# A four-layer graph network on one core: chunk 2 in place of chunk 1 goes by a one-hot matrix, and the node stage is a deeper pipeline in another order, with three output steps on GpSimd

## The diff under test

1. **Chunks.** `FIRST_CHOSEN` begins with 2, and `CHOSEN` is 0 and `FIRST_CHOSEN`: chunk 1 gets no one-hot matrix, chunk 2 does, in layer 0 too. Both lists of layers 1 to 3 have 31 chunks, as before; layer 0 has 30 in place of 29. There are 31 matrices as before. That of chunk 2 is built whole during chunk 0 (`parts_built_in`), for which ACT runs `find_lanes` behind the exponentials of chunk 0; nothing is built in slot 52.
2. **Node stage, order.** PE, ACT and DVE go through another order with the steps of a group further apart: DVE's product comes after the addition to h and not right behind its reciprocal; L1162/L1165 (now L1246/L1254) belong to group i-2, the addition to h (L1235) to i-4, the scaling into `zn` (L1221) to i-6. There are 13 passes, and 15 in the last layer. The small tiles of variances and roots get a buffer for each group, and waits are added where a buffer of two is used again.
3. **Last layer, engines.** Bias (before: DVE L1208), centring (DVE L1219) and the final scaling (before: ACT L816, one instruction a tile; now one a group) are GpSimd instructions of a whole group.

```diff
-FIRST_CHOSEN = [c for c in range(NCH) if (c % 2 == 0 or c % 8 == 5) and 4 <= c <= 48]
-CHOSEN = [c for c in range(NCH) if c < 2 or (c % 2 == 0 or c % 8 == 5) and 4 <= c <= 48]
-BUILD_SLOT = {0: 50, 1: 52}
+FIRST_CHOSEN = [c for c in range(NCH) if (c % 2 == 0 or c % 8 == 5) and 2 <= c <= 48]
+CHOSEN = [0] + FIRST_CHOSEN
+BUILD_SLOT = {0: 50}
...
+def parts_built_in(c):
+    built = [(bank_built_for(c + 2), 1), (bank_built_for(c + 3), 0)]
+    if c == 0:
+        built = [(bank_built_for(2), 0)] + built
+    return [(n, part) for n, part in built if n is not None]
...
+            last = LAYERS - 1
+
+            def shift_last(i):
+                t, n = GROUPS[i]
+                z = zn[(last * NG + i) % 2][:, 0:n, :]
+                pool.wait_ge(zn_ready, last * (NG - 1) + i + 1)
+                nc.gpsimd.tensor_tensor(z, z, lnb[:, last:last + 1, :].broadcast_to([P, n, F]), ALU.add).then_inc(z_shifted, 1)
+
+            def centre_y(i):
+                t, n = GROUPS[i]
+                pool.wait_ge(mean3_ready, i + 1)
+                nc.gpsimd.tensor_tensor(yn[i % 2][:, 0:n, :], zn[(last * NG + i) % 2][:, 0:n, :],
+                                        mean3[i][:, 0:n].unsqueeze(2).broadcast_to([P, n, F]), ALU.subtract).then_inc(y_ready, 1)
+
+            def scale_y(i):
+                t, n = GROUPS[i]
+                pool.wait_ge(rstd3_ready, i + 1)
+                nc.gpsimd.tensor_tensor(x_sb[:, t:t + n, :], yn[i % 2][:, 0:n, :],
+                                        rstd3[i][:, 0:n].unsqueeze(2).broadcast_to([P, n, F]), ALU.mult).then_inc(fin_ready, 1)
+
+            for i in range(NG + 2):
+                if 1 <= i <= NG:
+                    if i >= 3:
+                        pool.wait_ge(fin_ready, i - 2)
+                    centre_y(i - 1)
+                if i < NG:
+                    shift_last(i)
+                if 2 <= i:
+                    scale_y(i - 2)
...
                     add_rows(layer, c)
-                    if c == 0 and 1 in chosen(layer):
-                        add_by_one_hot(layer, 1, 0)
...
-                turn_z(layer * NG, 0, GROUPS[0][1])
-                for i in range(NG + 1):
+                for i in range(NG + 4):
                     q = layer * NG + i
-                    if i + 1 < NG:
-                        turn_z(q + 1, i + 1, GROUPS[i + 1][1])
+                    if 3 <= i < NG + 3:
+                        turn_hid(q - 3, i - 3, GROUPS[i - 3][1])
+                    if 4 <= i:
+                        convolve(q - 4, i - 4, GROUPS[i - 4][1], layer)
+                    if i < NG:
+                        turn_z(q, i, GROUPS[i][1])
+                    if 1 <= i <= NG:
+                        hidden(q - 1, i - 1, GROUPS[i - 1][1], layer)
                     if i < NG:
                         turn_in(q, GROUPS[i][1])
-                    if i >= 1:
-                        turn_hid(q - 1, i - 1, GROUPS[i - 1][1])
-                    if i < NG:
-                        hidden(q, i, GROUPS[i][1], layer)
-                    if i >= 1:
-                        convolve(q - 1, i - 1, GROUPS[i - 1][1], layer)
...
                     exponents(layer, c)
+                    if layer == 0 and c == 0:
+                        find_lanes(bank_built_for(2))
...
-                for i in range(NG + 4):
+                final = layer == LAYERS - 1
+                for i in range(NG + 8 if final else NG + 5):
...
+                    if 5 <= i < NG + 5:
+                        square_h(q - 5, i - 5, *GROUPS[i - 5])
+                    if 3 <= i < NG + 3:
+                        copy_hid(q - 3, GROUPS[i - 3][1], layer)
```

More of the change, by code:

```diff
@@ L139 @@
 assert sum(WIDTHS) == COLS and NCH % SLOTS == 0 and NCH % 2 == 0 and NT % GB == 0 and SUB * P == NB1H * BANK_COLS
-assert all(tiles(c) == KT for c in BANKS) and min(BANK_SLOTS) >= 4 and SKIP < BANK // P
+assert all(tiles(c) == KT for c in BANKS) and min(BANK_SLOTS) >= 2 and SKIP < BANK // P
 def gnn_kernel(nc, x_nodes, x_t, dst_stream, src_tiles, src_banks, attr_t, enc_node_w, enc_node_b, enc_edge_w, enc_edge_b,
@@ L448, in _ @@
                     if layer == 0:
-                        for part in (1, 0):
-                            n = bank_built_for(c + 2 + (part == 0))
-                            if n is not None:
-                                store_part(n, part)
+                        for n, part in parts_built_in(c):
+                            store_part(n, part)
                         n = bank_built_for(c + 2)
@@ L837, in _ @@
                             k = c if part == 1 or c == 0 else c + 1
-                            if k in CHOSEN and k != 1 and CHOSEN.index(k) + HOT_SLOTS < len(CHOSEN):
+                            if k in CHOSEN and CHOSEN.index(k) + HOT_SLOTS < len(CHOSEN):
                                 load_part(layer, CHOSEN.index(k) + HOT_SLOTS, part)
-                        if c == 1:
-                            for part in range(len(PARTS)):
-                                load_part(layer, CHOSEN.index(1) + HOT_SLOTS, part)
                     n = bank_built_for(c + 3)
@@ new lines, in nodes @@
+                        ns.mark(v.reciprocal(agg_parts[:, t:t + n, :, 0, :], agg_parts[:, t:t + n, :, 0, :]))
+                        inverted = ns.n
+                    if 6 <= i < NG + 6:
+                        j, z_at = i - 6, (q - 6) % 2
+                        t6, n6 = GROUPS[j]
+                        dve.wait_ge(sd2_ready, q - 5)
+                        ns.link(v.reciprocal(rstd2[j][:, 0:n6], sd2[j][:, 0:n6]))
+                    if final and 7 <= i < NG + 7:
+                        n7 = GROUPS[i - 7][1]
+                        dve.wait_ge(node_step, summed)
+                        v.tensor_scalar(mean3[i - 7][:, 0:n7], mean3[i - 7][:, 0:n7], 1.0 / F, None, ALU.mult).then_inc(mean3_ready, 1)
@@ new lines, in nodes @@
+                    if 6 <= i < NG + 6:
+                        z = zn[z_at][:, 0:n6, :]
+                        if final and 2 <= j:
+                            dve.wait_ge(y_ready, j - 1)
+                        elif 2 <= j:
+                            dve.wait_ge(z_ready, layer * (NG - 1) + j - 1)
+                        for k in range(n6):
+                            ins = v.scalar_tensor_tensor(out=zn[z_at][:, k, :], in0=h_sb[:, t6 + k, :], scalar=rstd2[j][:, k:k + 1],
+                                                         in1=lng[:, layer, :], op0=ALU.mult, op1=ALU.mult)
+                            if not final and j == NG - 1:
+                                ns.mark(ins)
+                        if final or j < NG - 1:
+                            ins.then_inc(zn_ready, 1)
@@ new lines, in nodes @@
+                    if final and 8 <= i:
+                        n8 = GROUPS[i - 8][1]
+                        dve.wait_ge(sd3_ready, i - 7)
+                        v.reciprocal(rstd3[i - 8][:, 0:n8], sd3[i - 8][:, 0:n8]).then_inc(rstd3_ready, 1)
+                    if 2 <= i < NG + 2:
+                        if q >= 4:
+                            dve.wait_ge(hid_t, q - 3)
+                        v.tensor_tensor(hid[r][:, 0:m, :], hid_bank[r][:, 0:m * HID].rearrange("p (k e) -> p k e", k=m),
+                                        rstd1[i - 2][:, 0:m].unsqueeze(2).broadcast_to([P, m, HID]), ALU.mult).then_inc(hid_ready, 1)
@@ new lines, in nodes @@
+                    if final and 6 <= i < NG + 6:
+                        if j == 0:
+                            dve.wait_ge(nodes_landed, 16)
+                        dve.wait_ge(z_shifted, layer * (NG - 1) + j + 1)
+                        for k in range(n6):
+                            ns.mark(v.scalar_tensor_tensor(out=zn[z_at][:, k, :], in0=zn[z_at][:, k, :], scalar=0.0, in1=x_sb[:, t6 + k, :],
+                                                           op0=ALU.max, op1=ALU.add, accum_out=mean3[j][:, k:k + 1]))
+                        summed = ns.n
@@ L1234, in _ @@
                     if layer == 0:
-                        if bank_built_for(c + 2) is not None:
-                            build_part(bank_built_for(c + 2), 1)
-                        if bank_built_for(c + 3) is not None:
-                            build_part(bank_built_for(c + 3), 0)
+                        for n, part in parts_built_in(c):
+                            build_part(n, part)
                         if c == PREP_CHUNKS[-1] + 1:
```

129 lines of the change are left out of this document (47 added, 82 removed).

## What the kernel has to compute

```python
def _genconv(h, edge_attr, src, dst, w1, b1, g1, bb1, w2, b2, t):
    msg = relu(h[src] + edge_attr) + 1e-7
    m = msg * t
    ex = exp(m - segment_max(m, dst)[dst])
    alpha = ex / (segment_sum(ex, dst)[dst] + 1e-16)
    agg = segment_sum(msg * alpha, dst)
    z = relu(layernorm((h + agg) @ w1 + b1, g1, bb1))
    return z @ w2 + b2

h = x @ enc_node_w + enc_node_b                 # 3125 nodes x 64
e = edge_attr @ enc_edge_w + enc_edge_b         # 103125 edges x 64
h = _genconv(h, e, ...layer 0...)
for i in range(1, 4):
    h = h + _genconv(relu(layernorm(h)), e, ...layer i...)
y = relu(layernorm(h))
return layernorm(x + y)
```

## The kernel as it stood

| | us |
|---|---|
| median of 3 runs | 3391.94 (3390.1 to 3404.55) |
| the profiled execution's own time | 3384.12 |
| its span | 3382.3 |

### One profiled run, no edit

One profiled execution on the slowest core, in us unless ns is written; L12 is line 12 of the kernel. 1 busy time (PEld: TensorE's weight loads), 2 busy tenths in 40 slices (PEclk: granted clock), 3 DMA queues, 4 the chain that ended last, 5 costly groups with the idle time before them and its releaser, 6 DMA issues.

```text
span 3382.3 us, 55124 instructions
## 1 busy us (share of the span) xinstructions
PE 2694.6 (80%) x21852; PEld 1357.2 (40%) x21852; DVE 2799.7 (83%) x2658; ACT 1671.7 (49%) x2288; POOL 2361.9 (70%) x2446
## 2 busy tenths in 40 slices
PE   2778878878189889988759899889947988899854
PEld 1334434434054444444334444444424444444423
DVE  6899999999748888888876888988885888788895
ACT  2566664455334454444544444544453445444555
POOL 5777777676267777777657777777756777777761
PEclk9989888999579999988859999999967999999975
DMA  5999999999839999999857999999965999999981
GB/s 148 271 295 308 305 294 282 294 276 295 222 125 280 287 292 304 303 288 285 213 145 237 301 297 292 288 293 305 264 164 180 282 295 291 286 299 291 285 196 27
DMA packets 1047267, 878.27 MB, mean 260 GB/s; under 512 B 911066, under 2 KB 937183, under 8 KB 1015200
## 3 DMA queue, kind: packets, MB, share of 16 engines
q1 hardware_dynamic: 940912, 478.76, 54.9%
q10 hardware_dynamic: 28960, 305.28, 24.3%
q0 software_dynamic: 77136, 90.71, 10.5%
HBM read 555.79 MB, written 318.70 MB: 259 GB/s over the span
## 4 chain that ended last, share of the span: by engine, by line
DVE 28%; PE 24%; SPq 15%; POOL 10%; issue 9%; DMA 9%; ACT 5%; DVEq 0%; POOLq 0%; ACTq 0%
PE X L608 19%; SPq L387 10%; POOL gath L520 9%; DMA keep<-keep_dram 7%; DVE decay L972 6%; DVE state_all L1003 6%; DVE rows_all L958 4%; SPq L377 4%; DVE X L977 3%; DVE state_all L987 3%; PE X L589 2%; ACT X L728 2%; ACT msg L726 1%; DVE one_hot L1074 1%; PE X L618 1%
## 5 line engine op out<-in xcount | busy, mean ns | idle before, releaser
L520 POOL DMA_INDIRECT gath<-z_table,idx x2248 | 2186.2, 973 | 796.8 <-issue 695.5
L608 PE MATMUL X<-one_hot,z_parts 128*64 128x512 fp8e5 x11550 | 1355.0, 397 | 137.8 <-DVE one_hot L1074 111.5
L608 PEld LDWEIGHTS X<-one_hot,z_parts 128*64 128x64 bf16 x11550 | 667.4, 115 | 864.4 <-issue 158.9
L608 PE MATMUL X<-between,z_parts 128*64 128x512 fp8e5 x6750 | 768.9, 388 | 0.9 <-DMA between<-one_hot_dram 0.8
L738 ACT ACTIVATE decay<-X 128x1024 f32<-128x1024 f32 (+2 forms) x216 | 209.1, 968 | 971.9 <-DVE X L977 954.7
L608 PEld LDWEIGHTS X<-between,z_parts 128*64 128x64 bf16 x6750 | 382.6, 112 | 396.1 <-issue 78.0
L589 PE MATMUL X<-attr,enc_edge 64*64 64x512 f32 (+1 forms) x1648 | 271.8, 710 | 307.1 <-DVE state_all L1003 298.6
L958 DVE STREAM_TRANSPOSE rows_all<-state_all 128x1024 f32<-128x1024 f32 (+3 forms) x432 | 505.7, 1171 | 11.6 <-DMA rows_table<-rows_all 4.1
L987 DVE TENSOR_TENSOR_SCAN state_all<-decay,state_all,X 128x1024 f32<-128x1024 f32 (+2 forms) x216 | 468.1, 2167 | 20.0 <-ACT X L743 20.0
L972 DVE TENSOR_TENSOR_SCAN decay<-X,decay 128x1023 f32<-128x1023 f32 (+2 forms) x216 | 477.2, 2209 | 7.7
L1003 DVE TENSOR_TENSOR_SCAN state_all<-decay,state_all,X 128x1024 f32<-128x1024 f32 (+2 forms) x216 | 467.9, 2166 | 0.0
(11 more groups left out here) (179 smaller groups left out, 1279.5 us busy)
## 6 DMA issues: line engine op xcount, KB each, us to landing
rows_table<-rows_all SPq DMA_DIRECT2D x784, 256.0 KB
attr<-attr_t SPq DMA_DIRECT2D x196, 512.0 KB
one_hot<-one_hot_dram ACTq DMA_DIRECT2D x48, 1920.0 KB
between<-one_hot_dram ACTq DMA_DIRECT2D x45, 1920.0 KB
one_hot<-one_hot_dram ACTq DMA_DIRECT2D x48, 1280.0 KB
one_hot_dram<-one_hot SPq DMA_DIRECT2D x31, 1920.0 KB
between<-one_hot_dram ACTq DMA_DIRECT2D x45, 1280.0 KB
one_hot_dram<-one_hot SPq DMA_DIRECT2D x31, 1280.0 KB
```

The costliest lines, as they stand in the source:

```text
L520: pool.indirect_dma_start(out=gath[s][:, n * F:(n + 1) * F], out_offset=None, in_=z_table, in_offset=bass.IndirectOffsetOnAxis(ap=idx[:, c ...
L608: last = nc.tensor.matmul(x[h * F:(h + 1) * F, BANK:CH], z_parts[:, i * GB + k, third, :], bank[:, k, i, h * BANK:(h + 1) * BANK], start=F ...
```

## On the chip

Run time went down by 1.8%.

| | before | changed |
|---|---|---|
| median of 10 runs, us | 3390.04 | 3325.71 (3322.05 to 3339.54) |
| profiled execution: own time, span, us | 3384.12, 3382.3 | 3342.14, 3340.3 |

The ratio is 0.9815, with an interval of 0.9795 to 0.9835: 1.9% faster, 63 us. 3330 was forecast, 3304 to 3358 was the range. The runs of the changed kernel lie in two heaps, near 3323 and near 3338, and its profiled execution is from the upper one; the trace of before is from the lower end of its runs.

The account below looks back on a forecast made before the run. Edge stages were bound by a nearly full engine, layer heads by POOL's gathers, node stages by hand-overs between engines. Terms of -5.6 - 9 - 0 - 3 - 8 - 8 - 28 = -61.6 us gave 3330 us, range 3304 to 3358.

Parts of the forecast that it names:

- Node stage last (-28): Last layer's node stage: 74.5 us falls to 46.5 with steps a pass apart; bounds -20 and -35.
- POOL's steps are hidden: Last node stage: POOL's 21 group steps at 0.68 us, 14.3 us in 46, are hidden.
- POOL and DVE wait for each other: Rival, last stage: POOL's 21 steps alternate with DVE's two-input instructions, 14.3 us more, 3344 us; chance 0.05.
- One of the signs named for a wrong forecast: Node stages: the forecast is wrong if granted clock moves by more than 0.1 there.
- Node stages of layers 1 and 2 (-8 each): Layers 1 and 2: node stages of 46.1 us fall to 38 each; bounds -4 and -14.
- the first rival: Clock rises in node stages: layers 1 and 2 -13 each, last -34, layer 0 -5; 3312 us; chance 0.10.
- the same formula: Node stages of layers 1 and 2: 42.5 us at half clock and 31.4 at full, weighted by clock: 39, taken as 38.
- Node stage of layer 0 (-3): Layer 0's node stage: less DVE queue before the reciprocal, +1.5 us behind it, nearly 3 less; bounds 0 and -6.7.
- Late building (-5.6): Layer 0's tail: one matrix fewer built late saves DVE 5.6 us; bounds -5.4 and -5.6.
- Head of layer 0 (-9): Layer 0's head: chunk 2 needs 8 gathers fewer, 10 us of POOL, of which 9 us gained; bounds 0 and -10.
- Chunks in layers 1 to 3 (0): Layers 1 to 3: gathers only change order, PE waits at chunk 11 anyway, 0 us; bounds 0 and -3 a layer.
- One price among the rivals: Slower-through-POOL rival, last stage 25 + 21x long at x us a step: 3402 us at x = 5; chance 0.04.

Follow-up runs that it names:

- chunks_only: The kernel before with only the chunks' part of the change, its node stage as before: 0.13% or 4 us faster, interval up to 1.0003.
- node_only: The changed kernel without the chunks' part, so only the node stage is new: 0.9852 of the kernel before, 50 us faster.
- all_three: Changed kernel, last layer's three steps back on DVE/ACT, chunk 2's first matmuls behind chunk 1's transposes in layer 0, chunks 0 and 1 for layers 1-3: 1.0142, 3436.3 us.
- out3_back: Changed kernel with the last layer's bias and centring on DVE and final scaling on ACT again, new order kept: 0.9817 of the kernel before.

## Looking back

### Why the prediction was right, step by step

The sum was 61.6 us, and measured were 63 us (0.9815), on two other chips 52 and 62. The mechanism of its largest terms, the order of the node stages, was right. Its terms were less good than its total, and that the two agree within 2 us is luck.

- **Node stage last (-28): right in its length, wrong in its end.** 46.1 us measured, 46.5 forecast, but the 4.7 us more behind POOL's last instruction were not in the sum: -23.7. The way to 46.5 was partly luck. PE took 32 us (3290 to 3322) where 36.8 at half clock stood in the sum, as its clock rose to 0.65 (0.71 in these 32 us), and what follows its last matmul at 3322 was 11.4 us, not 7.5. That POOL's steps are hidden held (0.51 to 0.73 us each, as taken from the earlier trace rows); that DVE loses 5.6 us of work did not, as 4.1 came back. The prediction went by POOL's bias in the earlier trace rows; the stretch is in DVE's rows. The rival "POOL and DVE wait for each other" was real as a mechanism and too dear in price (4.1 of DVE's time, not 14.3 of the stage). One of the signs named for a wrong forecast came true here: the granted clock moved by more than 0.1, from 0.54 to 0.65.
- **Node stages of layers 1 and 2 (-8 each): right mechanism, too small.** 35.4 us in place of 38. The clock rose to 0.72, a part of the first rival; with 44% at full speed the same formula gives 0.56 x 42.5 + 0.44 x 31.4 = 37.6; the other 2 us are not explained.
- **Node stage of layer 0 (-3): right in its size, and only in part for its reason.** 3.7 us in the first pair of profiles. The new order gave 2.0 of them (3.4 less of queue, 1.4 more behind the reciprocal; forecast were 4.0 and 1.5). The other 1.7 came with POOL's earlier rows. They belong to the chunks: `chunks_only`, with the old order, has POOL's last `add_tiny` 52.2 us after the last running maximum, and `node_only`, with the new one, at 54.9.
- **Late building (-5.6): right**: 5.5 us between chunk 48 and the end, in ten profiles.
- **Head of layer 0 (-9): wrong, by nearly all of it.** Chunk 1 (forecast 81) and chunk 3 (114.2) came at 80.3 and 113.4, chunk 5 (146.5) at 148.7. The step that failed is "from there to chunk 11, which waits for gathers, the gain lies between 6.4 and 10". It took the gathers of the chain for the limit of that stretch. They were the last to arrive, but right behind them came the stores of the matrices on full DMA engines, PE's wait for the building, and then DVE. The DMA shares of 0.98 and 1.00 stood in the earlier trace rows, and the sum used only the engines' figures beside them. Of the matrix of chunk 2 the sum counted the building and the matmuls, and not the 4 MB of loads and stores that come with it in the head. 0.8 us remained at chunk 48, within the spread.
- **Chunks in layers 1 to 3 (0): not contradicted.** With the swap PE waits for gathers at chunks 1 and 3 of each layer, 3.4 to 8.9 us in the first two profiles of the changed kernel, and 0 to 2.3 us in those of `node_only`, `all_three` and before. In the whole layers most of that is given back: 2217.6 us on average over nine profiles with the swap, 2214.5 over four without, `all_three` among them. 3 us in three layers are less than the spread of either set (2208 to 2227, and 2212 to 2217), so no cost or gain of the swap is shown here. That PE waits for gathers at chunk 11 in any case held in part: it does so in layers 1 and 2 of the changed kernel (2.1 and 2.5 us) and not in layer 3, and in `out3_back` in none of the three. DVE's maximum of chunk 11 starts 182.8 us after layer 1's first gather and started 182.1 us after it before.

The terms as measured, -0.8 - 5.5 - 3.7 - 10.7 - 10.7 - 23.7 + 3, make -52. The head was too high by 8, the last stage by 4 and layers 1 to 3 by 3, and layers 1 and 2 too low by 5; together they missed by 10. The 52 agree with 0.9847 and not with 0.9815, whose interval ends at 0.9835; these 10 us are not explained, and they are what brings the measured 63 next to the sum.

One price among the rivals was miscalculated: at 5 us a step POOL's 21 steps make the last stage 25 + 105 = 130 us, 55.5 longer, which less the 33.6 of the other terms is 3391.94 + 21.9 = 3414 and not 3402. The steps took 0.51 to 0.73 us, so nothing hangs on it.

### What to carry to other kernels

When a stage's engines are all half idle, count the round trips of one group through the lists: pulling the steps a pass apart took 23% off two such stages and 38% off the last, and moving steps to another engine took nothing. Before you book a gain for an earlier transfer, ask what else arrives within a few microseconds of it; and whether the change itself adds transfers there. Here a DMA share of 0.98 to 1.00 in the same windows was the sign that other transfers were next. Before you move work to an idle engine, ask whether the engine that you relieve is the full one in that stretch (here it was ACT, and the work taken off DVE brought 0.1 us). Look at the durations of the busy engine beside it too, not only of the idle one, and at what the idle one does after its last instruction.

### What the runs showed that was not expected

- A program whose POOL instructions run to the end closes 6.9 to 7.0 us after the last of them (nine profiles with `scale_y` or `centre_y` on POOL), and 2.2 to 2.3 us after the last instruction of ACT where POOL had finished long before (five). SP is then seen waiting for PE's sequencer, not for POOL.
- DVE's scaling of one tile, 279 ns, takes up to 670 ns beside a centring on POOL of 614 ns.
- Layer 0 with 32 matrices in place of 31 moves 254 GB/s instead of 294 at full DMA engines, and the kernel takes 110 us more. The cause is open.
